# Graph attention layer on eight cores: norm rows spread by TensorE, ScalarE's side work moved to even units, Wo in split single-pass products

## The chip, the cores and the metric

The kernel runs on the eight cores of one Trainium2 chip. Each core has a matrix engine (TensorE, PE in the profile), VectorE (DVE), ScalarE (ACT), GpSimd (POOL) and SyncE (SP), which issues the transfers. The metric is the device time in microseconds of the slowest core. Three runs of the kernel before took 640.81, 641.69 and 641.87 us.

## The reference

A graph attention layer with a feed-forward network, wrapped in a residual and a norm. Sources and targets are 4096 rows of 512 values, in 8 heads of 64:

```python
hs = layer_norm(x, ln1_scale, ln1_bias)
ht = layer_norm(h_target, ln1_scale, ln1_bias)
q = (ht @ Wq + bq).reshape(T, H, HD) / jnp.sqrt(jnp.float32(HD))
k = (hs @ Wk + bk).reshape(S, H, HD)
v = (hs @ Wv + bv).reshape(S, H, HD)
logits = jnp.einsum('thd,shd->hts', q, k)
logits = jnp.where(edge_mask[None] != 0, logits, NEG)
probs = jax.nn.softmax(logits, axis=-1)
ctx = jnp.einsum('hts,shd->thd', probs, v).reshape(T, D)
ht = ht + ctx @ Wo + bo
ht = layer_norm(ht, ln2_scale, ln2_bias)
ff = jax.nn.gelu(ht @ W1) @ W2
out = layernorm(x + ht + ff)
```

The node masks are left out here. `adj` (4096 x 4096, some 0.8% ones) is the edge mask. All is fp32.

## The kernel before

Each core owns 512 targets and works through all 4096 sources in 8 chunks of 512, a **period** p each. A period has 16 **units**: for each of 4 pairs of heads and each of 4 tiles of 128 sources, one unit is the scores of the pair (6 products), an exponential, the mask, the sum of probabilities and the product with V. Below, unit u of a period is counted from 0 to 15; in the code `at = u % UNITS`.

Precision is bought by splitting: a matrix becomes a high part in the reduced type fp32r and the rest in a low part, and a product becomes three single-pass products (high x high, low x high, high x low). x, Wq, Wk, Wv, Q and K go this way; the product with V and that with Wo are full fp32.

Beside period p the next chunks are prepared, in a pipeline with fixed places:
- x of chunk p + 2 in rows is loaded (`load_x`), VectorE takes mean and variance (`moments_of_x`, units 0 to 3), GpSimd the inverse deviation, ScalarE and VectorE the columns of mean and deviation in two parts (`cols_hi`, `cols_lo`). `columns_to_rows` writes these columns to DRAM and reads them back as rows, which `rank_rows` takes into the operand of a last small product that does the norm's correction.
- x transposed is loaded in 4 tiles (`load_xt`), split into high (ScalarE, `x_hi`) and low (VectorE, `x_lo`), and projected to K and V by TensorE in the even units (`project_both`); ScalarE and VectorE evacuate it (`take`).
- The adjacency of chunk p + 1 comes in two halves into one buffer (`load_adj`). ScalarE makes sizes (`adj_sizes`, Abs) and from them a byte mask (`edges`, Sign); then the buffer is free for the next half.

The order of the work is written out by hand, a list for each engine, with semaphores between them; each engine does its list in order and an instruction that waits holds all that is behind it. So it is with SyncE: a load whose wait is not over holds the loads behind it. There is one scores buffer, so the scores of unit u + 1 wait for the exponential of unit u. TensorE's list for two units is: scores of the even one, projections (24 products), scores of the odd one, the products with V of the two units before. `x_tiles`, `rank_due`, `moments_done` and `done_tasks` say in which unit an engine does what of the pipeline; in the ScalarE loop they stand behind the unit's exponential. The order of SyncE in periods 1 to 6 is in `sync`: x rows, `columns_to_rows(p + 2)`, two tiles of x transposed, the second half of the adjacency of p + 1, two more tiles, the first half of p + 2.

In the last period, with nothing left to prepare, the sums of probabilities become denominators, and the context of a head pair, multiplied by their inverse, gets its bias (`context`) and goes through Wo (`attention_out`). Then come the second norm and the feed-forward network in 16 tiles, whose weights W1 and W2 are split as they are used.

## Time and profile before

| | |
|---|---|
| median of three runs | 641.69 us |
| the profiled execution | 638.16 us |
| its span, slowest core | 636.2 us |
| spans of all cores | 629.4 to 636.2 us |
| TensorE busy | 566.8 us, 89% |
| VectorE busy | 465.1 us, 73% |
| ScalarE busy | 306.3 us, 48% |
| GpSimd busy | 71.9 us, 11% |

All durations are from one profiled execution on the slowest core. The span runs from the first to the last instruction; the profiled execution's own time is 2.0 us longer. TensorE's granted clock is a share of full speed (2.4 GHz); it was 0.964 to 0.980 on average on the eight cores. An instruction's row has its start, its duration, engine, line, what it writes and reads (f_prob: probabilities, f_adj: adjacency, f_zt: split x, f_kst: K, f_sums: sums and context, f_xt: x transposed or Wo), and in brackets how long the engine was idle before it and what released it. A full fp32 product leaves two records for one instruction.

### The profile page before, as it was taken

How to read it: one execution, taken by the hardware profiler on the slowest of the kernel's cores; microseconds unless marked ns; L12 is line 12 of the kernel's file. 1: busy time of each engine (PE TensorE's matmuls, PEld its weight loads, DVE VectorE, ACT ScalarE, POOL GpSimd, SP SyncE). 2: the span in 40 equal slices, each digit the busy share in tenths (PEclk: the TensorE clock that was granted, in tenths of full speed). 3: DMA queues.
4: the chain of work that ended last, by engine and by line, in shares of the span. 5: the costliest groups of instructions: out<-in, count | busy, mean ns of one | idle time of the engine just before them, and what ended most of it. 6: DMA issues, size and time to landing. Idle time of an engine off the chain costs nothing.

```text
span 636.2 us, 9294 instructions; the slowest of 8 cores (629.4 to 636.2 us)
## 1 busy us (share of the span) xinstructions
PE 566.8 (89%) x3539; PEld 371.6 (58%) x3539; DVE 465.1 (73%) x553; ACT 306.3 (48%) x391; POOL 71.9 (11%) x57
## 2 busy tenths in 40 slices
PE   1787989899999999899999989999889996999992
PEld 0554646565665666556656656576534445888871
DVE  5854786788988989889888988887878637434344
ACT  2364454546555665645565466555445532433320
POOL 3320001001001000100100100000000032444421
PEclk9998899999999999999999999999978897999997
DMA  8830254141412141131132112012392020000001
GB/s 230 278 106 16 68 90 128 3 125 42 84 53 67 3 134 47 22 102 51 50 57 79 35 2 66 2 31 70 106 339 85 1 66 2 1 1 1 1 1 70
DMA packets 36073, 43.19 MB, mean 68 GB/s; under 512 B 17377, under 2 KB 17377, under 8 KB 36022
## 3 DMA queue, kind: packets, MB, share of 16 engines
q1 hardware_dynamic: 36022, 42.53, 24.5%
q8 instruction: 30, 0.49, 0.3%
q14 instruction: 21, 0.17, 0.1%
HBM read 41.24 MB, written 1.11 MB: 67 GB/s over the span
## 4 chain that ended last, share of the span: by engine, by line
PE 69%; DVE 10%; ACT 8%; DMA 6%; issue 4%; SPq 1%; ACTq 0%; POOLq 0%; POOL 0%; DVEq 0%
PE f_w_ps L2173 21%; PE f_acc_ps L2229 13%; PE f_s_ps L2218 13%; PE f_acc_ps L2335 7%; ACT f_prob L1735 4%; PE f_acc_ps L2345 3%; PE f_s_ps L2345 3%; DVE f_prob L1913 3%; PE f_w_ps L2155 3%; DMA f_z<-in_x 2%; DMA f_adj<-in_adj_t 2%; DVE f_sums L1932 2%; DMA f_rows<-scr_cols 1%; PE f_w_ps L2243 1%; PE f_acc_ps L2194 1%
## 5 line engine op out<-in xcount | busy, mean ns | idle before, releaser
L1913 DVE TENSOR_TENSOR f_prob<-f_prob,f_edge 128x1024 f32<-128x1024 f32 x128 | 156.4, 1222 | 64.9 <-ACT f_prob L1735 53.6
L1735 ACT ACTIVATE f_prob<-f_s_ps,f_top,f_x_scale 128x1024 f32<-128x1024 f32 x114 | 137.5, 1206 | 96.0 <-PE f_s_ps L2218 81.1
L2173 PE MATMUL f_w_ps<-f_wkv,f_zt 64*128 64x512 f32 x768 | 182.0, 391 | 0.1
L2173 PE MATMUL f_w_ps<-f_zt,f_wkv 64*128 64x512 f32 x720 | 176.0, 391 | 1.9 <-DVE f_kst L1890 1.9
L1932 DVE TENSOR_TENSOR f_sums<-f_sums,f_prob 128x1024 f32<-128x1024 f32 x120 | 147.0, 1225 | 4.2
L2173 PEld LDWEIGHTS f_w_ps<-f_zt,f_wkv 64*128 64x128 f32 x720 | 133.4, 186 | 19.0 <-DVE f_kst L1890 2.3
L2218 PE MATMUL f_s_ps<-f_q,f_kst 64*128 64x512 f32 x768 | 120.3, 415 | 26.8 <-ACT f_prob L1735 19.0
L2173 PEld LDWEIGHTS f_w_ps<-f_wkv,f_zt 64*128 64x128 f32 x768 | 137.8, 186 | 8.9 <-PE f_w_ps L2173 0.5
L2229 PE MATMUL f_acc_ps<-f_prob,f_v 128*64 128x512 f32 x512 | 130.3, 632 | 0.0
L2218 PEld LDWEIGHTS f_s_ps<-f_q,f_kst 64*128 64x128 f32 x768 | 69.3, 186 | 91.1 <-ACT f_prob L1735 40.0
L2229 PEld LDWEIGHTS f_acc_ps<-f_prob,f_v 128*64 128x64 f32 x512 | 32.3, 141 | 62.7 <-issue 54.8
L2063 DVE TENSOR_TENSOR f_hg<-f_prob,f_hg 128x512 fp32r<-128x512 f32 x16 | 28.1, 1759 | 47.0 <-ACT f_hg L1788 47.0
L1578 POOL TENSOR_TENSOR f_w<-f_w_raw,f_w 128x1024 fp32r<-128x1024 f32 x16 | 38.3, 2393 | 189.9 <-ACT f_w L1768 189.9
L2335 PE MATMUL f_acc_ps<-f_hg,f_w 128*128 128x512 f32 (+1 forms) x216 | 48.8, 381 | 3.8 <-DVE f_hg L1886 3.8
L1558 POOL TENSOR_TENSOR f_x_rstd<-f_x_var,f_minus_half 128x4 f32<-128x4 f32 x8 | 13.7, 1708 | 311.7 <-DVE f_x_var L1840 311.7
L2335 PEld LDWEIGHTS f_acc_ps<-f_hg,f_w 128*128 128x128 f32 x216 | 39.5, 204 | 10.8 <-DVE f_hg L1886 4.3
L1669 ACT CAST f_kst<-f_w_ps 128x512 fp32r<-128x512 f32 x32 | 18.8, 587 | 50.0 <-PE f_w_ps L2146 50.0
L1768 ACT CAST f_w<-f_w_raw 128x1024 fp32r<-128x1024 f32 x16 | 16.7, 1048 | 42.8 <-PE f_s_ps L2345 41.6
L1739 ACT ACTIVATE f_prob<-f_s_ps,f_top,f_x_scale 128x512 f32<-128x512 f32 x28 | 20.3, 773 | 21.5 <-PE f_s_ps L2218 21.5
L2345 PE MATMUL f_acc_ps<-f_w,f_hg 128*128 128x512 f32 x96 | 24.5, 392 | 0.5 <-DVE f_hg L2063 0.5
L1890 DVE TENSOR_TENSOR f_kst<-f_w_ps,f_kst 128x512 fp32r<-128x512 f32 x32 | 21.9, 685 | 4.1 <-ACT f_kst L1669 4.0
L1675 ACT ACTIVATE f_v<-f_w_ps,f_x_rstd 128x512 f32<-128x512 f32 x32 | 22.1, 692 | 4.3 <-PE f_w_ps L2146 4.3
(125 smaller groups left out, 462.6 us busy)
## 6 DMA issues: line engine op xcount, KB each, us to landing
f_xt<-in_xt SPq DMA_DIRECT2D x32, 256.0 KB, 3.4
f_adj<-in_adj_t SPq DMA_DIRECT2D x16, 512.0 KB, 4.2
f_w_raw<-in_w SPq DMA_DIRECT2D x4, 2048.0 KB, 16.5
f_z<-in_x SPq DMA_DIRECT2D x28, 256.0 KB, 2.7
f_ht<-in_h_target SPq DMA_DIRECT2D x4, 256.0 KB, 7.0
f_sums<-in_Wq SPq DMA_DIRECT2D x2, 512.0 KB, 9.0
f_v<-in_x SPq DMA_DIRECT2D x1, 1024.0 KB, 11.7
f_sums<-in_Wk SPq DMA_DIRECT2D x2, 512.0 KB, 14.1
```

The source lines that it names most:

```text
L1578: pool.tensor_tensor(w12[:, f % WR, 1], raw(f), w12[:, f % WR, 0].bitcast(F32), ALU.subtract).then_inc(f_lo_ok, 1)
L1675: act.activation(v_sb[:, c % 2, q], result, ACT.Copy, scale=x_rstd[:, c % 3, q:q + 1]).then_inc(act_took, 1)
L1735: act.activation(prob[:, u % PR], s_ps[:], ACT.Exp, bias=top[:, 3, m:m + 1], scale=scale).then_inc(exp_ok, 2)
L1890: dve.tensor_tensor(kst[:, m, 1], result, kst[:, m, 0].bitcast(F32), ALU.subtract).then_inc(dve_took, 1)
L1913: dve.tensor_tensor(prob[:, u % PR], prob[:, u % PR], edge[:, p % 2, j].unsqueeze(1).broadcast_to([P, 2, T]), ALU.mult).then_inc(prob_ok, 1)
L1932: dve.tensor_tensor(sums[:, m], first, prob[:, u % PR], ALU.add).then_inc(added, 1)
L2063: dve.tensor_tensor(g_lo[:, f % GR], g32[:, f % 2], g_hi[:, f % GR].bitcast(F32), ALU.subtract).then_inc(g_lo_ok, 1)
L2173: last = pe.matmul(task_bank(task), x, y, start=((part, k, i) == (0, 0, 0)), stop=False)
L2218: last = pe.matmul(s_ps[:, h], kst[rows, m, b, j * P:(j + 1) * P], q[rows, m], start=(i == 0), stop=(i == 2))
L2229: last = pe.matmul(acc_ps[rows, m], v_sb[:, p % 2, j, m * P + h * HD:m * P + (h + 1) * HD], prob[:, u % PR, h], start=((p, j) == (0, 0)), ...
L2335: last = pe.matmul(up_bank(f)[:, targets], w12[:, f % WR, b, cols], h2t[a][:, k, targets], start=(k == 0 and i == 0), stop=(k == KT - 1 an ...
L2345: last = pe.matmul(attn_bank(q), g[:, f % GR, cols], w12[:, f % WR, b, D:], start=(f == 0 and i == 0), stop=(f == FT - 1 and i == 2))
```

## The change

Four things are changed:

1. Scale and bias of the first norm are loaded as one row each and spread over the 128 partitions by two products with a row of ones (`spread_rows`), into the scores buffer, from where VectorE reads them.
2. ScalarE's work for the pipeline stands in even units only, ahead of the evacuations. The adjacency's sizes and masks of the next chunk are in units 0, 4, 8 and 12 of periods 1 to 6 (before 5, 7, 11 and 13) and 4, 6, 8 and 14 of period 0; the splits of x in 2, 6, 8 and 10 (before 4, 6, 8, 10); the statistics columns 3 units behind the last moments instead of 1 (ScalarE) and 2 (VectorE); the rows' copy in unit 0 instead of 1.
3. The head is in another order: the weights' copies, the first chunk's splits, the first adjacency halves, and the sum of rank rows for V ahead of the first scores.
4. Wo is split in high and low parts (ScalarE and GpSimd), the context as well, and `attention_out` is three single-pass products. The low part of Wo takes room in the buffer that the last two loads of W1 and W2 need, so that these wait for the end of it.

```diff
-    scale1, bias1, bo_b, scale2, bias2 = (mem["rows"][:, i] for i in range(5))
+    bo_b, scale2, bias2 = (mem["rows"][:, i] for i in range(2, 5))
+    scale1, bias1 = (mem["s_ps"][:, i] for i in range(2))
...
-    wo = mem["xt"]
+    wo_raw = mem["xt"]
+    wo = zt[(LAST - 1) % 2]
+    ctx = tq
...
-    def x_tiles(u, ahead=0):
-
-        u += ahead
+    def x_tiles(u):
+
         p, at = u // UNITS, u % UNITS
         if p == 0:
-            return [(1, at)] if at < QT else [(2, at - 10)] if 10 <= at < 10 + QT else []
-        return [(p + 2, (at - 4) // 2)] if p + 2 < NC and 4 <= at < 12 and at % 2 == 0 else []
+            return {0: [(1, 0), (1, 1)], 2: [(1, 2), (1, 3)], 10: [(2, 0), (2, 1)], 12: [(2, 2), (2, 3)]}.get(at, [])
+        return [(p + 2, (2, 6, 8, 10).index(at))] if p + 2 < NC and at in (2, 6, 8, 10) else []
+
+    def edge_steps(u):
+
+        p, at = u // UNITS, u % UNITS
+        steps = {4: (0, 0), 6: (0, 1), 8: (1, 0), 14: (1, 1)} if p == 0 else {0: (0, 0), 4: (0, 1), 8: (1, 0), 12: (1, 1)}
+        return [steps[at]] if p < LAST and at in steps else []
...
-        return [1] if u == 7 else [p + 1] if 0 < p < NC - 1 and at == 1 else []
+        return [1] if u == 7 else [p + 1] if 0 < p < NC - 1 and at == 0 else []
...
-        load_rows("ln1_scale", 0, ln1_in)
-        load_rows("ln1_bias", 1, ln1_in)
+        for i, name in enumerate(("ln1_scale", "ln1_bias")):
+            sp.dma_start(mem["rows"][0:1, i], io[name].unsqueeze(0)).then_inc(ln1_in, 16)
...
-        sp.wait_ge(ident_ok, 6)
+        sp.wait_ge(ident_ok, 7)
         sp.dma_start(bk_row, io["bk_row"]).then_inc(cols_in, 16)
+        load_adj(0, 0)
         load_w(2)
-        load_adj(0, 0)
         load_x(1, 0)
         load_x(1, 1)
         sp.dma_start(mem["nm_i"][:], io["nodemask"]).then_inc(mask_in, 16)
+        load_adj(0, 1)
         for k in range(KT):
             load_xt(1, k)
-        load_adj(0, 1)
         load_x(1, 2)
...
+        def load_w12(i):
             half = mem[f"w12_raw{i // 2}"]
             sp.dma_start(half[:, 4 * (i % 2):4 * (i % 2) + 4], w12_rows[i]).then_inc(raw_in[i], 16)
+
+        load_w12(0)
+        load_w12(1)
...
+        sp.wait_ge(attn_ok, QT)
+        load_w12(2)
+        load_w12(3)
...
+        for half, parts in enumerate(W_HALF):
+            pool.wait_ge(w_hi_ok, 2 * len(WEIGHTS) + half + 1)
+            pool.tensor_tensor(wo[1][:, parts], wo_raw[:, parts], wo[0][:, parts].bitcast(F32), ALU.subtract).then_inc(w_lo_ok["pool"], 1)
...
-            act.activation(sums[:, m, 1, cols], sums[:, m, 1, cols], ACT.Identity, bias=bv[:, m:m + 1]).then_inc(ctx_ok, 1)
+            act.activation(ctx[0][:, m, cols], sums[:, m, 1, cols], ACT.Identity, bias=bv[:, m:m + 1]).then_inc(ctx_ok, 1)
+
+        def out_weights_hi(half):
+
+            parts = W_HALF[half]
+            act.wait_ge(late_in, 16 * 4)
+            wait_filled(act, ("K", LAST - 1, PAIRS - 1))
+            act.copy(wo[0][:, parts], wo_raw[:, parts]).then_inc(w_hi_ok, 1)
...
-        for half in range(2):
-            weights_hi("Q", half)
-        for q in range(QT):
-            take(("TQ", q))
+        take(("TQ", 0))
+        take(("TQ", 1))
+        weights_hi("Q", 0)
+        take(("TQ", 2))
+        weights_hi("Q", 1)
+        take(("TQ", 3))
         rank_cols_hi()
+        x_hi(0, 0)
+        x_hi(0, 1)
         take(("Q", 0))
-        for k in range(KT):
-            x_hi(0, k)
+        x_hi(0, 2)
+        x_hi(0, 3)
         scale_of_x(0)
         first_cols_hi()
         take(("Q", 1))
         weights_hi("K", 1)
         first_rank_rows()
         take(("Q", 2))
+        adj_sizes(0, 0)
+        edges(0, 0)
         take(("Q", 3))
         rank_hi_rows(0)
-        adj_sizes(0, 0)
-        edges(0, 0)
         weights_hi("V", 0)
+        weights_hi("V", 1)
         take(("K", 0, 0))
-        weights_hi("V", 1)
+        adj_sizes(0, 1)
+        edges(0, 1)
         rank_hi_rows(1)
...
+            for c in rank_due(u):
+                rank_rows(c)
+            for c in moments_done(u - 3):
+                scale_of_x(c)
+                cols_hi(c)
+            for i, step in edge_steps(u):
+                (adj_sizes if step == 0 else edges)(p + 1, i)
+            for c, k in x_tiles(u):
+                x_hi(c, k)
             for task in done_tasks(u):
                 take(task)
-            if u == 0:
-                adj_sizes(0, 1)
-                edges(0, 1)
-            if p < LAST:
-                at = u % UNITS
-                if at in (5, 11):
-                    adj_sizes(p + 1, at // 6)
-                if at in (7, 13):
-                    edges(p + 1, at // 8)
-            for c, q in x_tiles(u):
-                x_hi(c, q)
-            for c in moments_done(u - 1):
-                scale_of_x(c)
-                cols_hi(c)
-            for c in rank_due(u):
-                rank_rows(c)
-            if p == LAST and u % UNITS in (11, 14):
-                context(u % UNITS // 3 - 3)
+            if p == LAST and u % UNITS in (0, 4):
+                out_weights_hi(u % UNITS // 4)
+            if p == LAST and u % UNITS in (10, 14):
+                context(u % UNITS // 4 - 2)
...
+        def context_lo(m, q=None):
+            cols = slice(0, T) if q is None else slice(q * P, (q + 1) * P)
+            dve.wait_ge(ctx_ok, m + 1 + (q or 0))
+            dve.scalar_tensor_tensor(ctx[1][:, m, cols], sums[:, m, 1, cols], bv[:, m:m + 1], ctx[0][:, m, cols].bitcast(F32),
+                                     ALU.add, ALU.subtract).then_inc(ctx_lo_ok, 1)
...
-                dve.wait_ge(ln1_in, 16 * 2)
+                dve.wait_ge(pad_ok, 1)
...
-            for c in moments_done(u - 2):
+            for c in moments_done(u - 3):
...
+            if p == LAST and at in (11, 15):
+                context_lo((at - 11) // 4)
         context(2)
         inverse_den(PAIRS - 1)
+        context_lo(2)
...
+        def spread_rows():
+
+            pe.wait_ge(ln1_in, 16 * 2)
+            for i, row in enumerate((scale1, bias1)):
+                last = pe.matmul(row, ones_row, mem["rows"][0:1, i], start=True, stop=True)
+            last.then_inc(pad_ok, 1)
...
-            pe.wait_ge(ctx_ok, m + 1 + (q if m == PAIRS - 1 else 0))
+            pe.wait_ge(ctx_lo_ok, m + 1 + (q if m == PAIRS - 1 else 0))
             if (m, q) == (0, 0):
-                pe.wait_ge(late_in, 16 * 4)
+                pe.wait_ge(w_lo_ok["pool"], len(WEIGHTS) + 2)
             if (m, q) == (0, 1):
                 pe.wait_ge(ctx_raw_ok, 2)
             if (m, q) == (0, 2):
                 pe.wait_ge(exp_ok, 2 * len(units))
-            last = pe.matmul(attn_bank(q), sums[:, m, 1, q * P:(q + 1) * P], wo[:, m], start=(m == 0), stop=(m == PAIRS - 1))
+            for i, (a, b) in enumerate(((0, 0), (0, 1), (1, 0))):
+                last = pe.matmul(attn_bank(q), ctx[a][:, m, q * P:(q + 1) * P], wo[b][:, m],
+                                 start=(m == 0 and i == 0), stop=(m == PAIRS - 1 and i == 2))
...
+        spread_rows()
...
+        rank_sums(1)
 
         for u in range(0, len(units), 2):
             scores(u)
-            if u == 0:
-                rank_sums(1)
             both, parts = fill.get(u, ((), ()))
...
-                    if u == 0 and part == 0:
-                        turn_tops(0)
                     if u not in apart or part == 0:
                         project_both(both, part)
-                    if 0 < u < UNITS and units[u][2] == 0 and part == 0:
+                    if u < UNITS and units[u][2] == 0 and part == 0:
                         turn_tops(units[u][1])
...
-                for m, q in ((0, 1), (1, 0), (1, 1)):
-                    attention_out(m, q)
+                attention_out(0, 1)
...
-        attention_out(1, 2)
-        attention_out(1, 3)
+        for q in range(QT):
+            attention_out(1, q)
```

Two places in the listing of instructions, before and after. The first is **ScalarE in period 2**. Before, from the evacuation of V in unit 6 to the sizes of the adjacency's second half (f_prob is a unit's exponential, f_kst and f_v are evacuations, f_zt a split of x, f_adj the sizes, f_edge the mask):

```order
L1675 ACTIVATE f_v<-f_w_ps,f_x_rstd 128x512
L1609 ACTIVATE f_zt<-f_xt,f_cols 128x512
L1735 ACTIVATE f_prob<-f_s_ps,f_top,f_x_scale 128x1024
L1699 ACTIVATE f_edge<-f_adj 128x1024
L1735 ACTIVATE f_prob<-f_s_ps,f_top,f_x_scale 128x1024
L1609 ACTIVATE f_zt<-f_xt,f_cols 128x512
L1735 ACTIVATE f_prob<-f_s_ps,f_top,f_x_scale 128x1024 x2
L1669 CAST f_kst<-f_w_ps 128x512
L1675 ACTIVATE f_v<-f_w_ps,f_x_rstd 128x512
L1609 ACTIVATE f_zt<-f_xt,f_cols 128x512
L1735 ACTIVATE f_prob<-f_s_ps,f_top,f_x_scale 128x1024
L1692 ACTIVATE f_adj<-f_adj 128x1024
```

After, from the mask of the first half in unit 4 to the same sizes:

```order
L1727 ACTIVATE f_edge<-f_adj 128x1024
L1769 ACTIVATE f_prob<-f_s_ps,f_top,f_x_scale 128x1024 x2
L1635 ACTIVATE f_x_scale<-f_x_rstd 128x4
L1642 ACTIVATE f_x_cols<-f_x_mv 128x4
L1643 CAST f_x_cols<-f_x_std 128x4
L1630 ACTIVATE f_zt<-f_xt,f_cols 128x512
L1690 CAST f_kst<-f_w_ps 128x512
L1696 ACTIVATE f_v<-f_w_ps,f_x_rstd 128x512
L1769 ACTIVATE f_prob<-f_s_ps,f_top,f_x_scale 128x1024 x2
L1720 ACTIVATE f_adj<-f_adj 128x1024
L1630 ACTIVATE f_zt<-f_xt,f_cols 128x512
```

The sizes of the second half stood behind the exponential of unit 11 and stand behind that of unit 8.

The second is **VectorE in period 2** (f_prob is the mask, f_sums the addition, f_x_cols the statistics columns for which the chain of transfers waits). Before, units 5 and 6:

```order
L1913 TENSOR_TENSOR f_prob<-f_prob,f_edge 128x1024
L1932 TENSOR_TENSOR f_sums<-f_sums,f_prob 128x1024
L1869 SCALAR_TENSOR_TENSOR f_zt<-f_xt,f_cols,f_zt 128x512
L1850 SCALAR_TENSOR_TENSOR f_x_cols<-f_x_mv,f_x_cols 128x4
L1851 TENSOR_TENSOR f_x_cols<-f_x_std,f_x_cols 128x4
```

After:

```order
L1942 TENSOR_TENSOR f_prob<-f_prob,f_edge 128x1024
L1961 TENSOR_TENSOR f_sums<-f_sums,f_prob 128x1024
L1942 TENSOR_TENSOR f_prob<-f_prob,f_edge 128x1024
L1961 TENSOR_TENSOR f_sums<-f_sums,f_prob 128x1024
L1919 TENSOR_TENSOR f_kst<-f_w_ps,f_kst 128x512
L1879 SCALAR_TENSOR_TENSOR f_x_cols<-f_x_mv,f_x_cols 128x4
L1880 TENSOR_TENSOR f_x_cols<-f_x_std,f_x_cols 128x4
```

The columns moved behind unit 6 and its share of K. SyncE's list in this place is, after the change as before it, the columns to DRAM, back as rows, copies, two tiles of x, adjacency:

```order
L1454 DMA scr_cols<-f_x_cols 128x16
L1461 DMA f_rows<-scr_cols 4x512x1
L1465 DMA f_rows<-f_rows 4x512 x3
L1437 DMA f_xt<-in_xt 128x512 x2
L1442 DMA f_adj<-in_adj_t 128x2x512
```

Only the line numbers differ there.

## Rows read from the trace of the kernel before

**Rows 1.** one middle period and the one without preparation; us, busy (instructions), PEclk, DMA.

```profile
256.00:310.00 54.00, 50.81 (x362) 32.48 (x360) 47.05 (x52) 30.70 (x36) 1.92 (x1) 1.00 0.24 60
404.00:455.00 51.00, 51.00 (x354) 32.08 (x350) 42.01 (x38) 27.87 (x29) 0.00 (x0) 1.00 0.10 32
```

**Rows 2.** TensorE's timeline, period 2; start, us, line, out<-in, idle before, releaser.

```profile
206.87 0.96 PE L2218 MATMUL f_s_ps<-f_q,f_kst 64*128 64x512 f32 x6 [1.40 <-ACT f_prob L1735]
...
213.90 0.96 PE L2218 MATMUL f_s_ps<-f_q,f_kst 64*128 64x512 f32 x6 [0.55 <-ACT f_prob L1735]
```

**Rows 3.** ScalarE's timeline, periods 1 and 2.

```profile
175.22 1.06 ACT L1692 ACTIVATE f_adj<-f_adj 128x1024 f32<-128x1024 int32 x1 [2.35 <-DMA f_adj<-in_adj_t]
...
204.95 0.21 ACT L1614 ACTIVATE f_x_scale<-f_x_rstd 128x4 f32<-128x4 f32 x1 [2.81 <-POOL f_x_rstd L1558]
...
211.93 0.72 ACT L1609 ACTIVATE f_zt<-f_xt,f_cols 128x512 fp32r<-128x512 f32 x1
...
214.98 1.21 ACT L1735 ACTIVATE f_prob<-f_s_ps,f_top,f_x_scale 128x1024 f32<-128x1024 f32 x1 [0.29 <-PE f_s_ps L2218]
...
228.24 1.06 ACT L1692 ACTIVATE f_adj<-f_adj 128x1024 f32<-128x1024 int32 x1 [1.25 <-DMA f_adj<-in_adj_t]
```

**Rows 4.** the timeline of SyncE's queue, period 2; us is the issue.

```profile
210.24 0.33 SPq L1444 DMA_DIRECT2D scr_cols<-f_x_cols  x1
211.75 0.67 SPq L1451 DMA_DIRECT2D f_rows<-scr_cols  x1
220.81 1.85 SPq L1455 DMA_DIRECT2D f_rows<-f_rows  x3
222.70 0.94 SPq L1427 DMA_DIRECT2D f_xt<-in_xt  x2
223.69 0.43 SPq L1432 DMA_DIRECT2D f_adj<-in_adj_t  x1
```

**Rows 5.** VectorE's timeline, period 2.

```profile
202.83 1.23 DVE L1913 TENSOR_TENSOR f_prob<-f_prob,f_edge 128x1024 f32<-128x1024 f32 x1
204.09 1.22 DVE L1932 TENSOR_TENSOR f_sums<-f_sums,f_prob 128x1024 f32<-128x1024 f32 x1
...
212.53 0.68 DVE L1890 TENSOR_TENSOR f_kst<-f_w_ps,f_kst 128x512 fp32r<-128x512 f32 x1
```

**Rows 6.** the chain of waits, period 2; start, us, engine, what, line.

```profile
220.15 0.91 PE f_s_ps L2218 x6
```

**Rows 7.** SyncE's queue, ScalarE (periods 0, 1) and the landing of two adjacency loads.

```profile
114.61 0.33 SPq L1444 DMA_DIRECT2D scr_cols<-f_x_cols  x1
...
129.93 0.43 SPq L1432 DMA_DIRECT2D f_adj<-in_adj_t  x1
...
117.81 1.21 ACT L1735 ACTIVATE f_prob<-f_s_ps,f_top,f_x_scale 128x1024 f32<-128x1024 f32 x1 [4.60 <-DVE f_top L1906]
...
133.51 1.21 ACT L1735 ACTIVATE f_prob<-f_s_ps,f_top,f_x_scale 128x1024 f32<-128x1024 f32 x1 [1.68 <-PE f_s_ps L2218]
...
DMA to landing us min/median/max: 5.4/7.1/8.9
```

**Rows 8.** busy time and granted clock in and behind a gap of TensorE.

```profile
60.00:64.50 4.50, 0.20 (x1) 0.00 (x0) 0.00 (x0) 4.47 (x7) 0.00 (x0) 1.00 0.05 12
64.50:68.20 3.70, 3.62 (x19) 2.82 (x20) 3.19 (x4) 1.05 (x6) 0.00 (x0) 0.58 0.74 269
```

**Rows 9.** VectorE's timeline, head.

```profile
8.32 0.75 DVE L1809 SCALAR_TENSOR_TENSOR f_ht<-f_ht,f_mv,f_rows 128x512 f32<-128x512 f32 x1 [3.55 <-DMA f_rows<-in_ln_bias]
```

**Rows 10.** Wo and the last stage: TensorE's timeline, then VectorE's.

```profile
520.62 1.88 PE L2270 MATMUL f_acc_ps<-f_xt,f_sums 128*128 128x512 f32 x4
522.34 1.88 PE L2270 MATMUL f_s_ps<-f_xt,f_sums 128*128 128x512 f32 x4
...
552.62 2.88 PE L2335 MATMUL f_acc_ps<-f_hg,f_w 128*128 128x512 f32 x12
...
521.68 0.69 DVE L2037 TENSOR_TENSOR f_ht<-f_acc_ps,f_ht 128x512 f32<-128x512 f32 x1 [2.98 <-PE f_acc_ps L2270]
```

More of the change, by code:

```diff
@@ L1278, in fast @@
     bk_row = mem["rows"][0:1, 4]
+    ones_row = mem["rows"][0:1, 3, 0:P]
     bk_at = edge[0:1, 1].rearrange("p j t -> p (j t)").bitcast(F32)[:, 0:P]
@@ L2318, in tensor @@
         denominators(PAIRS - 1)
-        attention_out(1, 2)
-        attention_out(1, 3)
+        for q in range(QT):
+            attention_out(1, q)
         spread_inverse(PAIRS - 1)
```

18 lines of the change are left out of this document (10 added, 8 removed).

## The prediction

> **What bounds the kernel now.** I read the busy time by stretch first. In a middle period (one chunk of 512 source rows, 16 units of work, the names of the section on the kernel) TensorE is busy 50.8 of 54 us and VectorE 47.1; in the period in which no chunk is prepared TensorE has no gap at all [rows 1]. So TensorE bounds the middle, and what it loses there are a few gaps. TensorE's timeline shows them: 1.40 us ahead of the scores of unit 6 and 0.55 us ahead of those of unit 8 in period 2, a like one ahead of unit 12 [rows 2], with the same pattern in periods 1 to 5, each time released by ScalarE's exponential. With smaller ones this is 54.0 - 50.8 = 3.2 us a period [rows 1], 16 us over five periods. ScalarE's timeline says why: in unit 4 it stands 2.81 us until the inverse deviation comes from GpSimd, in unit 6 it does a split of x (0.72 us) behind the evacuation of K and V, so that the exponential of unit 7 starts late [rows 3].
>
> The third view is that of SyncE's queue, and it decides this case. The second half of the next adjacency chunk is issued at 223.69, behind a chain: columns of statistics to DRAM (210.24), back as rows (211.75), three copies of the rows (220.81, so 9.06 us for the way back), two tiles of x transposed (222.70) [rows 4]. The adjacency lands when ScalarE's idle of 1.25 us in unit 11 ends, at 228.24. From the first issue to there it is **18.0 us**, and already in unit 11 ScalarE waits for it, 1.25 us in period 2 and 2.35 in period 1 [rows 3].
>
> **ScalarE's extras in even units.** The listing shows the second adjacency half now right behind the exponential of unit 8, not of unit 11, and the statistics columns on VectorE behind unit 6 (and its share of K), not behind unit 5. SyncE's own order in this stretch is as before: the load still stands behind the chain. So the use moves 3 units up and the issue one down. Worked out for period 2, on the clock of before:
> - VectorE: the mask of unit 4 starts at 202.83, 203.5 with the x split that now stands in unit 3. Three masks with three additions are 3 x 2.5 = 7.5 (202.83 to 204.09, and 1.22), the share of K 0.68, the columns 0.1: ready at 211.8 [rows 5]. The exponentials need not be waited for: without the 1.40 us gap that of unit 6 ends at about 207.8.
> - The chain of 18.0 from there: the adjacency is there at 229.8.
> - ScalarE ends the exponential of unit 8 at 214.98 + 1.21 - 2.0 (both gaps ahead of it closed) = 214.2, and waits 15.6. Then the conversion (1.05) and a split of x (0.6 of pitch), so the exponential of unit 9 ends at 229.8 + 1.7 + 1.2 = 232.7.
> - TensorE could start the scores of unit 10 at 220.15 - 2.0 = 218.15 [rows 6]. They need the exponential of unit 9. Behind them in its queue stand the projections and all else. It stands **14.5 us**.
>
> Where I could be off: if VectorE does not lag (207.8 + 2.5 + 0.7) and the load lands a us sooner, 12.7 are left; with the slower landing of period 1 and more lag it is 16.8. Periods 2, 3 and 4 have the same queue: 3 x 14.5. In period 5 no x tiles stand ahead (0.9 less): 13.6. In period 1 the additions of the bias bo stand on VectorE as well and the landing was 1.1 us later (2.35 against 1.25): 16. Period 6 prepares nothing, and its load is free to go at once. Sum 73.1, bounds 64 to 84.
>
> Between periods 0 and 1 a weaker copy of it: the columns of chunk 2 are now ready in unit 12, about 3.9 us behind the start of its exponential (mask, wait for K, share of K). Before, the columns left at 114.61 and the adjacency was issued at 129.93, 15.3 later, and such a load takes 5.4 or 8.9 to land [rows 7]; with 5.4 it is there 24.6 behind that exponential. ScalarE wants it in unit 16, behind the exponential and a copy of rows: 133.51 - 117.81 + 1.21 + 0.6 = 17.5 [rows 7]. A wait of 7.1, of which TensorE's gap is 6.7; from both sides 4 and 10.
>
> **The slow clock behind a gap.** A gap as long as 14 us exists only at the start. The nearest is TensorE's 4.3 us idle at 60 to 64.5: in the 3.7 us of work behind it the granted clock is 0.58, that is mostly the lower of the two levels, 1.2 and not 2.4 GHz [rows 8]. 3.7 x 0.42 = 1.6 us lost. Six gaps: 9.6, between nothing (if VectorE is what lasts there) and 20.
>
> **What the move gives.** The 3.2 us of gaps a period close: splits and columns now stand ahead of the evacuations, in time in which ScalarE waits for TensorE anyway. -16. It could be nothing, since VectorE is busy 47.1 us already and cannot follow much below 50; the long wait just gives it room, so I take all of it.
>
> **Head.** The first normalization's scale arrives as 256 KB broadcasts and the first product with it starts at 8.32, after 3.55 us of waiting [rows 9]. Two rows of 2 KB come sooner, but TensorE has to spread them, 2 full fp32 products, for which the nearest row is the 0.86 us of a product with Wo [rows 10], twice that on the lower clock. I take 2 us gained, between 0 and 4. Putting the sum of rank rows ahead of the first scores, and the splits of x and the adjacency out of the way of the second exponential, takes most of the 4.3 us gap at 60 to 64.5 [rows 8]; with the waits for deviations that are put off here too I take twice that, 8. But the second half of chunk 1's adjacency is wanted in unit 8 instead of 11 of period 0 as well, three units or near 10 us sooner, and in SyncE's queue it stands behind the same chain and behind two tiles of x that wait for the statistics of units 6 and 7; it takes 5.4 to 8.9 to land [rows 7]. Of the 10 gained I let 7 go again. Head and period 0: -3, between -10 and +6.
>
> **Wo.** Before, each of 16 products takes two records, four records or two products 1.72 us of pitch (520.62 to 522.34), 0.86 each. Single pass products of this size stand in the last stage, 12 in 2.88, pitch 0.23: three are 0.69 [rows 10]. 16 x 0.17 = 2.7 us less in a stretch in which TensorE is the bound to its end, since the first residual starts at 521.68, when its product ends. The Trainium skill ("FP8 and Floating Point Precision", TensorE Precision Notes) counts four passes for true FP32; by that the saving would be a quarter of 16 x 0.86, 3.4 us instead of 2.7. What is added there is hidden: two copies and two subtractions for the split of Wo in units 0 and 4 of the last period, the low part of the context (four short operations on VectorE) beside the products of the third pair. Uncovered one of the four would count, as an estimate less than a us. The last two loads of W1 and W2 start behind Wo instead of far ahead; they are first needed in the ninth of the 16 tiles of the last stage. -2.7, between -4 and +1.
>
> **Sum.** The profiled execution takes 638.2 us, its span 636.2 and 2.0 around it. 638.2 + 73.1 + 6.7 + 9.6 - 16 - 3 - 2.7 = 705.9. The median of the runs is 3.5 above the profiled one (641.69), so 709.4, I say **709 us**. With the bounds of the terms, of which the five waits share one error, 697 to 721.
>
> **Rivals.**
> - The loads are in time, and only the gains stay: 641.7 - 16 - 10 - 2.7 = 613 us. Place: unit 8 of periods 1 to 5. For it speak TensorE's gaps, which the change does close. It decides when the time from columns to landed adjacency is short: at 3 us nothing is waited for, and at about 7 us waits and gains balance. The trace has 18.0, of which 9.06 are one transfer. 4%. This is also the case in which the change does what it says at no price.
> - A shorter chain, with the wait there but smaller: if the way back of the rows took 2 us, six gaps would each be 7.1 us less, 709 - 43 = 666. For it speaks that it moves 8 KB only. The Trainium skill ("DMA: Bandwidth & Descriptors", Anatomy of one DMA) fits a transfer by 2.0 us and its bytes, which would give that. Against it stands the 9.06 us in the queue of this kernel, with little else in flight [rows 4]. 5%.
> - VectorE takes ScalarE's place. It is 47.1 us busy in a period, every wait falls on it as well, and with all gaps kept the 16 us do not come: 725. For it: its lag at the start of each period, where the moments of x stand. Against: it has 14 us of rest in each period now. 12%.
> - The forecast: 79%.
>
> A measurement of this kernel can tell about 0.2%. Faster 4%, within 0.2% 1%, slower 95%. The range 688 to 726 leaves out the first two rivals and little of the third.
>
> **What the new profile would show.** Right: ScalarE's conversion of the adjacency with 14 to 17 us of idle released by the transfer, five times, and one of about 7; TensorE waiting as long ahead of the scores of unit 10; periods of some 65 us with the granted clock below 1 behind each wait; a last period and a last stage as before; Wo 2 to 3 us shorter. Wrong: conversions in unit 8 that start without idle, or an adjacency issued sooner than 13 us behind the columns.

## The result, and the profile after

The changed kernel takes **715.9 us** (three runs, 715.0 to 715.9) against 641.4 for the kernel before on the same chip: a ratio of 1.116, 95% interval 1.1135 to 1.1179. The forecast was 709, between 688 and 726. The profiled execution took 715.0 us. In some executions of most kernels here, and in all of a3's, the cores of a die show a lower granted clock (0.78 to 0.81 in a fourth run of the changed kernel, of 774.3 us) and take longer; the medians and ratios below leave those out.

The page of the changed kernel, its span, TensorE's busy time, TensorE in 40 slices, the granted clock in the same slices, and the chain of waits by line:

```profile
span 712.9 us, 9348 instructions; the slowest of 8 cores (706.9 to 712.9 us)
...
PE 576.3 (81%) x3559; PEld 382.6 (54%) x3559; DVE 472.0 (66%) x560; ACT 307.8 (43%) x393; POOL 76.5 (11%) x60
...
PE   4888849878199749956994799399998997899993
...
PEclk9999979979599959986997799799999899799997
...
PE f_w_ps L2213 16%; PE f_s_ps L2265 10%; PE f_acc_ps L2276 9%; DMA f_rows<-scr_cols 9%; PE f_acc_ps L2381 7%; DMA f_adj<-in_adj_t 5%; DVE f_prob L1942 5%; PE f_acc_ps L2391 3%; DVE f_sums L1961 3%; PE f_s_ps L2391 2%; ACT f_prob L1769 2%; PE f_w_ps L2195 2%; SPq L1465 2%; DMA scr_cols<-f_x_cols 2%; SPq L1437 1%
```

TensorE is hardly busier in all (576 against 567 us), but the span is 77 us longer. Its slices have seven holes (4, 7, 1, 4, 5, 4, 3), and the clock falls in or behind each. In the chain stand three links of one pipeline: the way back of the statistics (9%), the adjacency load (5%), the columns on their way out (2%). One middle period by stretch of time (columns as in [rows 1]), then three stretches behind one hole:

```profile
245.80:313.40 67.60, 52.69 (x360) 33.62 (x360) 47.27 (x52) 30.59 (x36) 1.92 (x1) 0.87 0.19 48
...
260.00:264.00 4.00, 3.90 (x18) 3.15 (x20) 3.82 (x4) 1.86 (x3) 0.00 (x0) 0.50 0.00 0
264.00:268.00 4.00, 4.00 (x28) 2.53 (x28) 2.35 (x3) 1.58 (x3) 0.00 (x0) 0.86 0.24 66
268.00:272.00 4.00, 4.00 (x34) 2.64 (x32) 3.17 (x4) 2.73 (x3) 0.00 (x0) 1.00 0.00 0
```

67.6 us where 54 were, and TensorE stands 15 of them, not 3.2 [rows 1]. What ends it is on ScalarE: the adjacency's conversion waits for its load. First what its line waited in all (94.9 us, 7 times), then three of the seven rows of its timeline:

```profile
  DMA f_adj<-in_adj_t: 94.9, 7
...
99.50 1.06 ACT L1720 ACTIVATE f_adj<-f_adj 128x1024 f32<-128x1024 int32 x1 [10.37 <-DMA f_adj<-in_adj_t]
...
257.29 1.06 ACT L1720 ACTIVATE f_adj<-f_adj 128x1024 f32<-128x1024 int32 x1 [15.48 <-DMA f_adj<-in_adj_t]
...
459.11 1.06 ACT L1720 ACTIVATE f_adj<-f_adj 128x1024 f32<-128x1024 int32 x1 [13.31 <-DMA f_adj<-in_adj_t]
```

TensorE's timeline has the same holes ahead of the scores of unit 10 (rows of periods 0, 1 and 2). The small ones of [rows 2] are gone but for one of 0.6 us a period (0.59 in period 1, 0.61 in the others):

```profile
102.77 1.65 PE L2265 MATMUL f_s_ps<-f_q,f_kst 64*128 64x512 f32 x6 [9.84 <-ACT f_prob L1769]
...
192.52 1.65 PE L2265 MATMUL f_s_ps<-f_q,f_kst 64*128 64x512 f32 x6 [17.05 <-ACT f_prob L1769]
...
260.10 1.65 PE L2265 MATMUL f_s_ps<-f_q,f_kst 64*128 64x512 f32 x6 [14.36 <-ACT f_prob L1769]
```

SyncE's queue in period 2, the answer to [rows 4]:

```profile
239.00 0.33 SPq L1454 DMA_DIRECT2D scr_cols<-f_x_cols  x1
240.50 0.67 SPq L1461 DMA_DIRECT2D f_rows<-scr_cols  x1
249.64 1.85 SPq L1465 DMA_DIRECT2D f_rows<-f_rows  x3
251.53 0.93 SPq L1437 DMA_DIRECT2D f_xt<-in_xt  x2
252.50 0.43 SPq L1442 DMA_DIRECT2D f_adj<-in_adj_t  x1
```

The chain is unchanged, 13.5 us from the columns to the load's issue and 18.3 to its landing (257.29). Only what waits for it has moved up.

### The profile page after: what moved, and what is told of

Its sections match the earlier page's. It is cut to its first block, busy times and chain, and to the rows that moved or that the text cites. A ratio compares the mean times of both kernels' runs of the same rounds, so it can differ in the third digit from the quotient of the medians.

```text
span 712.9 us, 9348 instructions; the slowest of 8 cores (706.9 to 712.9 us)
## 1 busy us (share of the span) xinstructions
PE 576.3 (81%) x3559; PEld 382.6 (54%) x3559; DVE 472.0 (66%) x560; ACT 307.8 (43%) x393; POOL 76.5 (11%) x60
## 2 busy tenths in 40 slices
DMA packets 35789, 42.67 MB, mean 60 GB/s; under 512 B 17347, under 2 KB 17347, under 8 KB 35738
## 4 chain that ended last, share of the span: by engine, by line
PE 55%; DMA 16%; DVE 13%; ACT 5%; issue 5%; SPq 4%; ACTq 0%; POOLq 0%; POOL 0%; DVEq 0%
PE f_w_ps L2213 16%; PE f_s_ps L2265 10%; PE f_acc_ps L2276 9%; DMA f_rows<-scr_cols 9%; PE f_acc_ps L2381 7%; DMA f_adj<-in_adj_t 5%; DVE f_prob L1942 5%; PE f_acc_ps L2391 3%; DVE f_sums L1961 3%; PE f_s_ps L2391 2%; ACT f_prob L1769 2%; PE f_w_ps L2195 2%; SPq L1465 2%; DMA scr_cols<-f_x_cols 2%; SPq L1437 1%
## 5 line engine op out<-in xcount | busy, mean ns | idle before, releaser
L2265 PE MATMUL f_s_ps<-f_q,f_kst 64*128 64x512 f32 x768 | 123.3, 425 | 99.5 <-ACT f_prob L1769 95.4
L2213 PE MATMUL f_w_ps<-f_wkv,f_zt 64*128 64x512 f32 x768 | 193.0, 408 | 0.0
L2213 PE MATMUL f_w_ps<-f_zt,f_wkv 64*128 64x512 f32 x720 | 187.0, 409 | 0.0
L2265 PEld LDWEIGHTS f_s_ps<-f_q,f_kst 64*128 64x128 f32 x768 | 70.9, 193 | 163.8 <-ACT f_prob L1769 116.6
L2213 PEld LDWEIGHTS f_w_ps<-f_wkv,f_zt 64*128 64x128 f32 x768 | 147.2, 197 | 12.3
L2213 PEld LDWEIGHTS f_w_ps<-f_zt,f_wkv 64*128 64x128 f32 x720 | 142.6, 198 | 19.8
L1961 DVE TENSOR_TENSOR f_sums<-f_sums,f_prob 128x1024 f32<-128x1024 f32 x120 | 149.0, 1242 | 4.1
L2276 PE MATMUL f_acc_ps<-f_prob,f_v 128*64 128x512 f32 x512 | 126.5, 616 | 0.0
L2276 PEld LDWEIGHTS f_acc_ps<-f_prob,f_v 128*64 128x64 f32 x512 | 31.4, 137 | 59.6 <-issue 53.7
L1720 ACT ACTIVATE f_adj<-f_adj 128x1024 f32<-128x1024 int32 x16 | 16.9, 1058 | 94.9 <-DMA f_adj<-in_adj_t 94.9
L1773 ACT ACTIVATE f_prob<-f_s_ps,f_top,f_x_scale 128x512 f32<-128x512 f32 x28 | 20.3, 774 | 16.7 <-PE f_s_ps L2265 15.4
L1630 ACT ACTIVATE f_zt<-f_xt,f_cols 128x512 fp32r<-128x512 f32 x32 | 22.3, 714 | 10.6 <-PE f_w_ps L2186 10.6
## 6 DMA issues: line engine op xcount, KB each, us to landing
f_w_raw<-in_w SPq DMA_DIRECT2D x4, 2048.0 KB, 12.9
f_v<-in_x SPq DMA_DIRECT2D x1, 1024.0 KB, 11.8
```

The source lines that it names most:

```text
L1630: act.activation(zt[c % 2][0][:, k], xt[:, k], ACT.Copy, scale=scale_col[:, k:k + 1]).then_inc(x_hi_ok, 1)
L1961: dve.tensor_tensor(sums[:, m], first, prob[:, u % PR], ALU.add).then_inc(added, 1)
L2213: last = pe.matmul(task_bank(task), x, y, start=((part, k, i) == (0, 0, 0)), stop=False)
L2265: last = pe.matmul(s_ps[:, h], kst[rows, m, b, j * P:(j + 1) * P], q[rows, m], start=(i == 0), stop=(i == 2))
L2276: last = pe.matmul(acc_ps[rows, m], v_sb[:, p % 2, j, m * P + h * HD:m * P + (h + 1) * HD], prob[:, u % PR, h], start=((p, j) == (0, 0)), ...
```

## Where the time went

VectorE masks the probabilities of every unit, 128 times, so the start of the first mask of each period cuts the kernel into pieces that can be compared between all kernels here (worked out from the rows of VectorE's timeline, of the slowest core where none is named; "to H" is from the first mask of period 7 to the first transposition for the second norm):

| us | first mask of p1 | p1 | p2 | p3 | p4 | p5 | p6 | p7 to H |
|---|---|---|---|---|---|---|---|---|
| before | 134.8 | 54.2 | 53.2 | 54.1 | 53.5 | 53.2 | 50.5 | 73.8 |
| after | 135.7 | 80.3 | 67.9 | 67.8 | 68.2 | 65.6 | 50.4 | 67.7 |
| before, early use alone (b1, core 5) | 140.3 | 66.5 | 67.2 | 65.8 | 67.3 | 65.0 | 51.1 | 68.2 |
| after, late use (a3, core 0) | 124.6 | 66.9 | 57.2 | 57.9 | 58.1 | 52.9 | 50.5 | 68.3 |
| after, plain rows (a4, core 2) | 125.7 | 61.6 | 59.4 | 59.9 | 59.6 | 57.8 | 50.5 | 69.4 |
| after, loads ahead (a5) | 125.3 | 52.6 | 51.1 | 51.2 | 51.1 | 51.2 | 50.5 | 71.8 |

## The experiments

My theory: the second adjacency half is used three units sooner and its load still stands behind the way of the statistics through DRAM; that alone makes the loss. Rivals: VectorE cannot follow a shorter period and the wait covers it; the rest of the new order is late; the load itself is slow.

**a1, the load ahead in periods 1 to 6.** On the changed kernel:

```diff
+            if p + 1 < NC:
+                load_adj(p + 1, 1)
             if p + 2 < NC:
                 columns_to_rows(p + 2)
             if p + 3 < NC:
                 load_xt(p + 3, 0)
                 load_xt(p + 3, 1)
-            if p + 1 < NC:
-                load_adj(p + 1, 1)
```

> The changed kernel, with one load moved in SyncE's order: in periods 1 to 6 the second half of the next adjacency is issued ahead of the columns of statistics, no more behind them, their way back and two tiles of x. Its own wait is then only for the mask of the first half, made in unit 4. Theory (TensorE waits in unit 8 because this load stands behind the chain of the statistics): the five gaps of periods 1 to 5 go, 17.1 + 14.4 + 13.9 + 14.3 + 12.2 = 71.8 us, and with them some 2 us of slow clock each; 715.9 - 72 - 10 = 634 us, and the two gaps of period 0 (9.8 and 7.5) stay. Rival (VectorE cannot follow a shorter period; the wait for the load only covers its lateness): periods of some 57 us instead of 53 to 54, so 650 us or more, with VectorE as what TensorE waits for. Second rival (the load itself is slow where it now lands, beside the columns): a wait of 3 to 5 us stays in each period, 655 us.

Measured: 636.3 us, a single run. The five waits at unit 8 are gone, periods 2 to 5 take 51.0 to 51.1 us, and the two gaps of period 0 and its end stayed (10.4 and 7.5). Moving one issue gives back 78.7 us between the two profiled executions. By the same measure the change had cost 76.8; so one issue outweighs the whole change, as far as one run can tell. VectorE follows a period of 51 us: that rival falls, and so does that of a slow load.

**a2, period 0 as well.** There the second half of chunk 1 goes right behind `columns_to_rows(1)`, and the first half of chunk 2 between the way back and its copies:

```diff
         columns_to_rows(1)
+        load_adj(1, 1)
...
-        load_adj(1, 1)
         load_x(3, 0)
         load_x(3, 1)
-        columns_to_rows(2)
+        columns_to_rows(2, (2, 0))
...
-        load_adj(2, 0)
```

> As the one before, and in period 0 as well: the second half of chunk 1's adjacency is issued right behind the first statistics' way back and its copies, ahead of the tiles of chunk 2, and the first half of chunk 2's between the way back of the second statistics and the three copies of them. Theory: the gaps of 9.8 and 7.5 us go as well, with 2 us of slow clock each, so 20 us below the kernel with only periods 1 to 6 changed: 613 to 617 us, well below the kernel before (641.4). Rival (the gains of the change are not there, as VectorE bounds a period at about what it was): 641 us, no better than before.

Measured: 622.0 us, ratio to before 0.968 (0.960 to 0.976). Faster than the kernel before by some 20 us, but 5 us or more above what I expected. No conversion waits for its load any more; the trace has a new gap in its place, in period 0. TensorE's row, then VectorE's ahead of it:

```profile
111.21 0.79 PE L2214 MATMUL f_w_ps<-f_zt,f_wkv 64*128 64x512 f32 x1 [5.78 <-DVE f_kst L1920]
...
101.37 0.69 DVE L1859 BATCH_NORM_STATS2 f_x_stats<-f_z 128x6 f32<-128x512 f32 x1 [7.83 <-DMA f_z<-in_x]
```

VectorE stands 7.8 us for a tile of x rows that was issued at 89.1, behind the adjacency, four transposed tiles and three broadcast rows, and landed 12 us later. The wait had moved to the next load in the queue.

**a5, these x rows ahead too.** `load_x(2, 2)` and `load_x(2, 3)` stand right behind `load_adj(1, 1)` in period 0:

```diff
         load_adj(1, 1)
+        load_x(2, 2)
+        load_x(2, 3)
         for k in range(KT):
             load_xt(2, k)
```

> The kernel with all adjacency loads ahead, and one more move in period 0: the two x rows loads of chunk 2 (tiles 2 and 3) stand right behind the second adjacency half, ahead of four transposed tiles and the three broadcast rows. In the kernel without this move VectorE stood 7.8 us until such a load landed at 101.4, and TensorE 5.8 us behind VectorE at 111.2. Theory (the half megabyte of adjacency that now goes first, with two megabytes of other loads, pushed these rows late): both gaps go, 622 - 5.8 = 616 us. Rival (VectorE is late there by its own work): 621 to 622, no change.

Measured: 614.2 us (613.9 to 615.5), ratio to before 0.9588 (0.954 to 0.963). As expected. A middle period by stretch of time, and the conversion in unit 8, which has no idle time ahead of it now:

```profile
237.00:288.20 51.20, 50.59 (x364) 31.75 (x362) 47.20 (x53) 30.60 (x37) 1.92 (x1) 1.00 0.25 65
...
229.37 1.06 ACT L1721 ACTIVATE f_adj<-f_adj 128x1024 f32<-128x1024 int32 x1
```

TensorE is busy 50.6 of 51.2 us. My first rival, all loads in time, was priced at 613.

**b1, the early use alone, in the kernel before.**

```diff
+            if p < LAST and u % UNITS == 8:
+                adj_sizes(p + 1, 1)
             for task in done_tasks(u):
                 take(task)
...
-                if at in (5, 11):
-                    adj_sizes(p + 1, at // 6)
+                if at == 5:
+                    adj_sizes(p + 1, 0)
```

> The kernel before, with one thing of the change: the sizes of the second adjacency half stand right behind the exponential of unit 8 instead of behind the evacuations of unit 11, in periods 0 to 6; the mask stays in unit 13. Theory: in period 2 the load lands at 228.24 and the exponential of unit 8 ends at 216.2, a wait of 12.0 us, five times, with 13 in period 1, some 5 to 9 in period 0, and 2 us of slow clock behind each: 641 + 61 + 7 + 12 = 721 us, between 700 and 730, so this one step by itself makes about all of the slowdown. Rival (the rest of the change makes it): below 670 us.

Measured: 711.5 and 717.7 us. One part of the second of the four steps makes by itself a slowdown of about this size. The size is better read from the middle of the eight cores, since the slowest one, core 7, was on a granted clock of 0.77 and 0.84 in periods 1 and 2. The median span of the cores is 634.8 us before, 701.6 here and 711.2 with the whole change: some 67 of the 76 us. The whole change waits longer (14.4 us of TensorE's time in period 2 against 10.0 to 11.7 on the cores here), and its gains hide part of that. ScalarE's, TensorE's and SyncE's rows in period 2:

```profile
256.30 1.06 ACT L1692 ACTIVATE f_adj<-f_adj 128x1024 f32<-128x1024 int32 x1 [11.79 <-DMA f_adj<-in_adj_t]
...
259.11 1.65 PE L2220 MATMUL f_s_ps<-f_q,f_kst 64*128 64x512 f32 x6 [10.65 <-ACT f_prob L1735]
...
238.09 0.33 SPq L1444 DMA_DIRECT2D scr_cols<-f_x_cols  x1
...
251.66 0.43 SPq L1432 DMA_DIRECT2D f_adj<-in_adj_t  x1
```

12.0 us of wait were worked out from the rows of before, 11.8 are there (11.1 to 12.9 on the eight cores). The rival "the rest of the change" falls.

**a3, the use put back.** In the changed kernel `edge_steps` has (1, 0) at 11 and (1, 1) at 13 in all periods.

> The changed kernel with only the second adjacency half's use put back: sizes in unit 11 and mask in unit 13 of every period, as before, and all of SyncE's order as in the changed kernel. Theory: the waits at unit 8 go, and as the columns leave one unit later than before the change, a wait of 3 to 5 us stays at unit 11 in each of five periods (1.25 to 2.35 before, plus some 3), so 716 - 89 - 12 + 20 = 635 us, between 625 and 645. Rival (the use is not what matters, the rest of the new order is late): over 680 us.

Measured: 665 to 674 us in five runs, a time that can't be compared with the others. The quickest core of the profiled execution has a span of 644.8 us, and even with that the 635 are missed by some 12. Of the gaps, here on core 0, those ahead of unit 11's adjacency are of the size expected (four of 3.9 to 4.3 us, and one of 1.5 in period 5). The one at the start of period 1, which I had counted as gone, is still there, since the first half's use stayed in unit 0:

```profile
135.08 1.65 PE L2265 MATMUL f_s_ps<-f_q,f_kst 64*128 64x512 f32 x6 [6.59 <-ACT f_prob L1769]
...
235.47 0.98 PE L2265 MATMUL f_s_ps<-f_q,f_kst 64*128 64x512 f32 x6 [4.10 <-ACT f_prob L1769]
```

That is about half of the 12 us. The rest is the slow clock, which I had taken as gone with the long gaps: periods 2 to 4 take 57.2 to 58.1 us, that is 51.1 + 4 + 2 to 3. A gap of 4 us costs here as much clock as one of 14.

**a4, the way back without its small pieces.**

```diff
-                             scr_cols[c % 2].rearrange("p (r q) -> r q p", r=4)).then_inc(rank_dma, 16)
+                             scr_cols[c % 2].rearrange("(r q a) b -> r q (a b)", r=4, q=QT)).then_inc(rank_dma, 16)
```

> The changed kernel, but the columns of statistics come back from DRAM as 16 plain pieces of 512 bytes, and not gathered element by element (2048 pieces of 4 bytes): the transposition of the statistics is left out, so only the time is of use. Theory (the chain columns, way back, copies, tiles, load sets TensorE's gaps, and the 9.1 us of the way back are the price of its small pieces): the way back takes 2 to 3 us, every one of the seven gaps is some 6.5 us less, and 2 us of slow clock less behind each that all but vanishes: 716 - 45 - 5 = 666 us. Rival (the 9.1 us are the wait for DRAM and the queue, whatever the pattern): 716 us.

Measured: 662.2 us, a single run. SyncE's queue in period 2 and TensorE's gap behind it, on core 2:

```profile
210.28 0.33 SPq L1454 DMA_DIRECT2D scr_cols<-f_x_cols  x1
211.75 0.27 SPq L1461 DMA_DIRECT2D f_rows<-scr_cols  x1
213.25 1.86 SPq L1465 DMA_DIRECT2D f_rows<-f_rows  x3
...
216.11 0.43 SPq L1442 DMA_DIRECT2D f_adj<-in_adj_t  x1
...
223.84 1.65 PE L2265 MATMUL f_s_ps<-f_q,f_kst 64*128 64x512 f32 x6 [6.81 <-ACT f_prob L1769]
```

The same 8 KB are back after 1.50 us, not 9.14, and the gap is 7.5 us less. In periods 1 to 5 the holes are 4.9 to 7.3 us long and were 12.2 to 17.1. So half or more of every hole was the price of 2048 pieces of 4 bytes. The Trainium skill ("DMA: Bandwidth & Descriptors", Rules for kernel authors) says that a last dimension that is not contiguous becomes one descriptor for each element; by that rule, the trace agrees: the changed kernel has 17347 packets of under 512 bytes and a4 has 3011, 7 x 2048 fewer. The second rival of the prediction (666 us if this transfer took 2 us) had the right price and the wrong condition: the pieces, not the bytes, set its time. The fit of the Trainium skill that the prediction names for it is stated there for transfers that GpSimd issues; these are SyncE's, and 1.50 us lie below its 2.0.

**b2, the part on Wo alone, in the kernel before.** The edit is that of the change's diff: `wo` in two parts, `context_lo`, three products in `attention_out`, `load_w12(2)` and `(3)` behind it.

> The kernel before with the part on Wo alone: split Wo, split context, three single pass products, the last two loads of W1 and W2 behind the product with Wo. Theory (16 products of 0.86 us become 16 of three times 0.23): 2.7 us less, 638.7 us. By the Trainium skill's four passes for true FP32 ("FP8 and Floating Point Precision", TensorE Precision Notes) it would be 3.4 less. Rival (VectorE's low part of the context and GpSimd's of Wo stand in the way, as products and normalization wait for the context of the last pair, not for TensorE): between no change and 2 us more, 641 to 643.

Measured: ratio 0.9976 (0.9952 to 1.0000), 1.5 us less, at most 3.1. The trace is sharper. From the last mask to the first transposition of the second norm three kernels without the split take 22.28 us each (b1, b3, b4), the kernel before, with a stretch of lower clock in it, 23.92; with the split it is 20.25 (b2, after) or, with such a stretch, 21.9 (a2, a5). Either way **2.03 us**. TensorE's rows in the changed kernel, to hold against [rows 10]:

```profile
597.12 1.52 PE L2318 MATMUL f_acc_ps<-f_zt,f_tq 128*128 128x512 f32 x6
598.48 1.52 PE L2318 MATMUL f_s_ps<-f_zt,f_tq 128*128 128x512 f32 x6
```

Two products in 1.36 us where 1.72 stood, 0.68 each, as assumed. From the last mask to the end of the last of them 16.7 us pass in b2 and 19.2 in b3, 2.6 less. But TensorE is then idle for 3.59 us, not 3.06, until VectorE's norm lets the transposition start, and 0.5 are gone again.

**b3, the spread rows alone, in the kernel before.** With the two one-row loads and a row of ones:

```diff
+            for i, row in enumerate((scale1, bias1)):
+                last = pe.matmul(row, ones_row, mem["rows"][0:1, i], start=True, stop=True)
+            last.then_inc(pad_ok, 1)
...
-                dve.wait_ge(ln1_in, 16 * 2)
+                dve.wait_ge(pad_ok, 1)
```

> The kernel before with scale and bias of the first norm spread by TensorE, and nothing else of the change. The changed kernel's trace has these products at 3.75 us, on the lower clock, and the first product with the scale at 7.68 instead of 8.32. Theory: 0.6 to 1.9 us less (the first projection of Q began 1.9 us sooner there, with the weights' copies moved as well): 640 us. Rival (what bounds the head is the arrival of h_target's tiles or the start of the first projections): no change, 641.4.

Measured: 637.0 us in two runs, against 640.9 for before on the same chip: some 4 us less, with no interval from two runs. TensorE's first projection of Q, VectorE's last two products with the inverse deviation, and GpSimd's subtraction for Wq beside them:

```profile
19.39 9.97 PE L2158 MATMUL f_w_ps<-f_tq,f_wq 128*128 128x512 f32 x36 [2.22 <-DVE f_tq L1889]
...
14.41 1.40 DVE L1819 SCALAR_TENSOR_TENSOR f_ht<-f_ht,f_rstd,f_s_ps 128x512 f32<-128x512 f32 x2
...
14.43 2.37 POOL L1594 TENSOR_TENSOR f_wq<-f_sums,f_wq 128x1024 fp32r<-128x1024 f32 x1
```

and the same three in the kernel before:

```profile
22.50 10.83 PE L2155 MATMUL f_w_ps<-f_tq,f_wq 128*128 128x512 f32 x36 [2.42 <-DVE f_tq L1886]
...
15.41 3.50 DVE L1816 SCALAR_TENSOR_TENSOR f_ht<-f_ht,f_rstd,f_rows 128x512 f32<-128x512 f32 x2
...
15.87 2.49 POOL L1591 TENSOR_TENSOR f_wq<-f_sums,f_wq 128x1024 fp32r<-128x1024 f32 x1
```

3.1 us gained at the first projection. Of these 0.9 come from the earlier scale (first product at 7.44 and not 8.32) and **2.1** from something that I had not looked for: VectorE's products no longer stretch while GpSimd works, now that one operand lies in PSUM. My 0.6 to 1.9 us were too small here. The profiled execution does not carry the gain to period 1 (first mask at 135.8, before 134.8): its granted clock in period 0 is 0.92, before 0.98.

**a6, Wq's copies first, on a5.** The two `weights_hi("Q", half)` stand ahead of the four `take(("TQ", q))` again.

> The fastest so far (all adjacency loads and the x rows ahead, 614.8 us), with ScalarE's two copies of Wq put back ahead of the four evacuations of the transposed targets, as before the change. In the kernel with spread rows alone the first projection of Q began at 19.39 us, in the fastest at 20.53, where TensorE waits 3.2 us for VectorE instead of 2.2. Theory (the copies between the evacuations put that off): 1 us less, 613.8 us. Rival (the first scores wait for later links of the head): 614.8, no change.

Measured: 614.4 us (six runs, 610.8 to 615.1). The first projection starts at 19.53 and not 20.53, and period 1 begins 1.1 us sooner, yet the median is 0.3 above that of a5: inconclusive, below what these runs tell apart.

**a7, the head filled, on a6.**

```diff
             turn(("TQ", q))
+            for _ in range(4 if q < QT - 1 else 8):
+                pe.transpose(w_ps[:, 0, 0:P], ident[:], ident[:])
```

> The kernel with Wq's copies first, and in the head 20 products without use between the transposes of the targets (four behind each of the first three tiles, eight behind the last), so that TensorE stands idle less before the projections of Q. Until now the first 16 of these took 6 us, 0.38 each, and from then 0.25 each. Theory (TensorE is slow there since it was idle most of the time before, as behind the waits at unit 8): the 36 products of the first projections take 9.0 to 9.5 us and not 10 to 10.4, and the whole is 1 us less. Rival (the slow start has nothing to do with idleness, or the fillers delay the transposes by as much): the 36 products take 10 us or more, and the time is the same or up to 1 us more.

Measured: 611.5 us (610.1 to 614.1), ratio to before 0.956 (0.950 to 0.962), the fastest kernel of this study, some 28 us below the kernel before. TensorE's first projections in a6, then in a7:

```profile
19.53 10.29 PE L2194 MATMUL f_w_ps<-f_tq,f_wq 128*128 128x512 f32 x36 [2.22 <-DVE f_tq L1914]
```

```profile
19.83 8.48 PE L2194 MATMUL f_w_ps<-f_tq,f_wq 128*128 128x512 f32 x36 [1.79 <-DVE f_tq L1914]
```

The same 36 products take 1.8 us less when TensorE has worked ahead of them. In a6 the first nine distances between them are 0.59, 0.43 (seven times) and 0.37 us and the others 0.22 to 0.24, in a7 all but the first (0.34) are. That the slow start follows idleness is shown by this; the 2.9 us between the medians are near the limit of the comparison.

**b4, the load ahead, in the kernel before.** The edit of a1.

> The kernel before, with one thing moved: in periods 1 to 6 the second adjacency half is issued ahead of the columns of statistics (which then wait for the mask in unit 7). It takes away what was left of the wait at unit 11 in the kernel before. Theory: its own waits of 1.25 to 2.35 us reached TensorE as gaps of 0.55 to 0.68 only, so 1 to 3 us less at most, 639 to 641 us, and the 26 us between the kernel before and the fastest one come from the change itself, once its load is there in time. Rival (the load order is what makes the fastest one fast): 630 us or less.

Measured: ratio 0.9999 (0.986 to 1.014), too wide to tell. On core 2 of the profiled execution no conversion waits any more, and the periods take 53.2 to 53.3 us, with the gaps of 1.40 and 0.55 us of [rows 2] in their places. So the order of loads by itself brings the kernel before at most 0.9 us in a period, and most of the 26.7 us between it and a5 is the change's own, once its loads are in time. Which of its parts they come from is shown for Wo (b2) and the spread rows (b3) alone; ScalarE's even units and the new order of the head had no run of their own.

## Why the prediction held, and where it missed

Term by term, in us against the profiled execution of before. Gaps are TensorE's rows; the slow clock is what is left of the periods 1 to 5 (+81.7) without the gaps and with the gain that a5 shows.

| term | predicted | measured |
|---|---|---|
| waits in unit 8 of periods 1 to 5 | 73.1 | 71.8 |
| wait at the start of period 1 | 6.7 | 7.5 |
| slow clock behind six gaps | 9.6 | 13.4 |
| small gaps closed, periods 1 to 5 | -16 | -11.0 |
| head and period 0 | -3 | +0.8 |
| Wo, and the last period | -2.7 | -6.1 |
| last stage | 0 | +0.4 |
| sum | 67.7 | 76.8 |

- **The mechanism and its price** held within 2% in sum and in period 2: the chain from the columns to the landed load (18.3 us, 18.0 used), ScalarE's wait (15.5, 15.6 worked out), TensorE's gap (14.4, 14.5). Period 1 came out a us longer (17.1, 16 used) and period 5 1.4 shorter (12.2, 13.6), so that ScalarE's five waits are 13.3 to 18.2 us where 14 to 17 were forecast. a1 and b1 show it from both sides: take it away and the loss is gone, put it alone into the kernel before and most of the loss is there.
- **The slow clock was mis-sized.** "3.7 x 0.42 = 1.6 us lost" was read from one gap of 4.3 us [rows 8]. The term measures 2.2 us a gap (2.3 to 2.8 in periods 2 to 5). In the stretches shown above the clock is 0.50 for 4 us and 0.86 for the next 4; TensorE's busy time of a middle period rises from 50.6 (a5) to some 53.
- **The closed gaps were mis-sized.** "The 3.2 us of gaps a period close" took one period's gaps for all five and let none stay. TensorE's gaps in periods 1 to 5 of the kernel before are 2.5 to 3.2 us, 13.9 in sum and not 16, and 0.6 us a period stayed. So a period of 51.2 us stands against 53.2 to 54.2: 11.0 in five.
- **Head and period 0**: the gain was right as a sum (9.5 with the loads in time, 10 predicted; of the 4.4 us gap that it was to close most of, 1.8 stayed), what it gives back was not: "I let 7 go again" was a wait of 10.4 us on ScalarE and a gap of 9.84 on TensorE, with its own slow clock, which the prediction did not count for this gap. The load was issued at 91.16, behind two tiles that waited for statistics, and the exponential of unit 8 had gone ahead by 8.9 us, nearly all that the head had won.
- **The first scale** came only 0.64 us sooner than in [rows 9] (7.68), since the two products that spread the rows took 3.75 us and not the 1.7 to 3.4 of the prediction's row. b3 shows a larger gain, which comes where GpSimd works beside VectorE.

```profile
3.89 3.75 PE L2251 MATMUL f_s_ps<-f_rows 1*128 1x512 f32 x4 [3.89 <-DMA f_rows<-in_ln_bias]
...
7.68 0.75 DVE L1838 SCALAR_TENSOR_TENSOR f_ht<-f_ht,f_mv,f_s_ps 128x512 f32<-128x512 f32 x1 [2.84 <-PE f_s_ps L2251]
```

- **Wo** was 2.0, not 2.7 (b2's trace): the products gave 2.6, but TensorE is not "the bound to its end", since behind them it waits 0.5 us longer for VectorE. The Trainium skill ("FP8 and Floating Point Precision", TensorE Precision Notes) would have made it 3.4 by four passes, and the run's ratio leaves up to 3.1. The other 4 us of that row are no part of the change: from period 7 to the second norm kernels without the split take 68.2 (b4) to 73.8 us (before), as the granted clock from there to the norm comes out (0.98 in b4, 0.88 before). The prediction had no term for that.
- **The offset** of 3.5 between profile and median was 0.9 here.

So the time came out 7 us above the forecast: mis-sized terms of +3.8 (clock), +5.0 (gaps), +3.8 (head) and -3.4 (last period), and -2.6 from the offset. That the errors stayed small in the sum rests on one term's being more than four times the next. Part of it is luck: -6.0 us of the offset and of the last period, most of which have nothing to do with the change, stand against +12.6. The rival of VectorE (12%) is refuted by a5, where it follows a period of 51.2 us while it is busy 47.2.
